# Second attention with the values as weights in four column strips, and one score round issued earlier

**Trace summary.** One profiled execution on the slowest core, in us unless ns is written; L12 is line 12 of the kernel. 1 busy time (PEld: TensorE's weight loads), 2 busy tenths in 40 slices (PEclk: granted clock), 3 DMA queues, 4 the chain that ended last, 5 costly groups with the idle time before them and its releaser, 6 DMA issues.

```text
span 357.2 us, 5796 instructions
## 1 busy us (share of the span) xinstructions
PE 297.6 (83%) x1826; PEld 220.9 (62%) x1834; DVE 255.5 (72%) x653; ACT 130.2 (36%) x231; POOL 111.7 (31%) x89
## 2 busy tenths in 40 slices
PE   0499899798999999999878999758998889774875
PEld 0344344477898898898864555327787677534554
DVE  0679979454567677677879777885367779699893
ACT  1257667222523532532322333453222243321221
POOL 8307999913304224001134111271001211122110
PEclk9999989968999999999999999995699999878676
DMA  7900000000000000200000000000000000000001
GB/s 218 272 1 1 0 0 2 0 0 2 0 2 1 0 0 0 61 0 2 2 0 2 0 0 4 0 0 2 0 2 1 2 2 2 0 1 0 15 15 29
DMA packets 9675, 5.70 MB, mean 16 GB/s; under 512 B 2196, under 2 KB 9143, under 8 KB 9655
## 3 DMA queue, kind: packets, MB, share of 16 engines
q1 hardware_dynamic: 8576, 4.30, 4.6%
q10 hardware_dynamic: 1079, 1.14, 0.9%
HBM read 4.92 MB, written 0.52 MB: 15 GB/s over the span
## 4 chain that ended last, share of the span: by engine, by line
PE 56%; DVE 24%; issue 9%; ACT 6%; DMA 1%; POOL 1%; DVEq 1%; ACTq 1%
PE outs L1433 8%; PE outs L1671 6%; PE ring L1399 3%; PE ring L1402 2%; PE scores L1346 2%; PE scores L1357 2%; PE scores L1354 2%; PE outs L1359 2%; PE ring L1383 2%; PE scores L1348 2%; PE ring L1446 2%; DVE kT_lo L848 2%; PE scores L1653 2%; PE scores L1419 1%; DVE big L932 1%
## 5 line engine op out<-in xcount | busy, mean ns | idle before, releaser
L1671 PE MATMUL outs<-big,pe_room 128*128 128x96 f32 x256 | 36.3, 299 | 2.8 <-ACT pe_room L672 1.9
L364 POOL TENSOR_TENSOR rn<-ssq,mhalf 128x24 f32 (+1 forms) x8 | 33.1, 4162 | 11.7 <-DVE ssq L822 11.7
L1671 PEld LDWEIGHTS outs<-big,pe_room 128*128 128x128 f32 x256 | 33.6, 209 | 4.9 <-ACT pe_room L672 2.5
L865 DVE TENSOR_REDUCE negmax<-ring 128x2 bf16<-128x512 f32 x32 | 22.1, 690 | 17.6 <-PE ring L1402 16.4
L1433 PE MATMUL outs<-big,pe_room 128*128 (+1 forms) x256 | 34.3, 280 | 0.0
L1433 PEld LDWEIGHTS outs<-big,pe_room 128*128 128x128 f32 x256 | 32.0, 197 | 0.5
L672 ACT ACTIVATE pe_room<-scores 128x1024 f32<-128x1024 f32 x16 | 16.3, 1026 | 42.4 <-PE scores L1653 42.4
L368 POOL TENSOR_TENSOR qkn<-big,rn 128x1536 f32<-128x1536 f32 x8 | 22.1, 2762 | 19.8 <-PE ring L1383 19.7
L1115 DVE TENSOR_REDUCE negmax<-ring 128x4 bf16<-128x1024 f32 x16 | 19.6, 1225 | 10.4 <-PE ring L1630 10.2
L553 ACT ACTIVATE qz_hi<-ring 64x512 fp32r<-64x512 f32 x16 | 9.5, 591 | 42.7 <-PE ring L1383 42.6
L1419 PE MATMUL scores<-qz_hi,kT_hi 128*128 128x256 f32 x64 | 24.6, 385 | 0.2 <-DVE mblk L872 0.2
(11 more groups left out here) (263 smaller groups left out, 733.3 us busy)
## 6 DMA issues: line engine op xcount, KB each, us to landing
c_rows<-in_ctx SPq DMA_DIRECT2D x1, 512.0 KB, 4.6
x_rows<-in_x SPq DMA_DIRECT2D x1, 512.0 KB, 5.9
qkn<-in_w SPq DMA_DIRECT2D x1, 512.0 KB, 9.2
wkv_s<-in_wkv SPq DMA_DIRECT2D x1, 512.0 KB, 7.8
out_rows<-x_rows SPq DMA_DIRECT2D x8, 64.0 KB, 1.5
cst<-in_consts ACTq DMA_DIRECT2D x1, 454.0 KB, 7.3
bc<-in_vecs ACTq DMA_DIRECT2D x1, 384.0 KB, 7.1
qkn<-in_qweights SPq DMA_DIRECT2D x1, 384.0 KB, 8.0
```

Of the source, the lines that this page charges most:

```text
L364: nc.gpsimd.tensor_tensor(rn[:, t, :], ssq[:, t, :], mhalf[:, :], ALU.pow).then_inc(normed, 1)
L865: nc.vector.tensor_reduce(negmax[par][:, 2 * pair:2 * pair + 2], R[PAIR_BANK[pair]][:, :].rearrange("p (h n) -> p h n", h=2), axis=AX.X, o ...
L1671: last = mm(O[r // 2][:, (h % 4) * VN:(h % 4 + 1) * VN], probs[r // 2][:, (r % 2) * 4 + 2 * m + e, :], v1[:, t, m, h * V1:h * V1 + VN], st ...
```

**Old kernel.**

| what | value |
|---|---|
| median of 3 runs | 357.27 us |
| the profiled execution's own time | 359.2 us |
| its span | 357.2 us |
| TensorE busy | 297.6 us (83%) |
| VectorE busy | 255.5 us (72%) |
| ScalarE busy | 130.2 us (36%) |
| mixing instructions of the second attention (L1671), TensorE busy | 36.3 us, 256 instructions |
| these run from | 245.0 to 305.6 us |
| mean granted TensorE clock | 0.924 of full speed |

**Computes.**

```python
s_a = jnp.einsum('bhtd,bhkd->bhtk', q_a, k_a)
s_t = jnp.einsum('bhtd,bhkd->bhtk', q_t, k_t) * ratio_g
w = jax.nn.softmax(jnp.concatenate([s_a, s_t], axis=-1) / np.sqrt(HD), axis=-1)
v = jnp.concatenate([v_a, v_t], axis=2)
out = jnp.einsum('bhtk,bhkd->bhtd', w, v)
out = lin(out.transpose(0, 2, 1, 3).reshape(B, T, C), W_o, b_o)
x = out + x
xn = (x - mu) / jnp.sqrt(var + EPS) * gamma[e] + beta[e]
x = jax.nn.relu(lin(xn, W_ffn, b_ffn))
```

**Patch.** The values become the weights: 32 columns per head (16 of values, 16 of ones), each head in one of four 32-partition strips of the output, and the probabilities stream, 128 columns. The output is thus transposed, heads on partitions, denominators beside them. ScalarE copies it to `o_padT`, TensorE transposes it back, and VectorE divides all 8 heads at once (`divide1`). The whole mix of a tile is now one piece, after both exponentials and after the transpose of the next tile's maxima. The next tile's first score round comes ahead of the shifted scores. On VectorE the saving of y and the small moments move behind both maxima, and `z_normalized` of tile `t - 2` moves to the start of tile `t`.

```diff
-        v1 = big2[:, 0:B * 2 * W1].rearrange("p (b c n) -> p b c n", b=B, c=2)
+        v1 = big2[:, 0:4096].rearrange("p (b c h n) -> p b c h n", b=B, c=2, h=H)
+        o_padT = sb("o_padT", [P, 2, P])
...
-            nc.gpsimd.memset(v1[:, :, :, H * V1:W1], 0.0)
-            nc.gpsimd.memset(v1[:, :, :, 0:H * V1].rearrange("p b c (h n) -> p (b c) h n", n=V1)[:, :, :, DH1:V1],
-                             1.0).then_inc(v1_ones, 1)
+            nc.gpsimd.memset(v1.rearrange("p b c h n -> p (b c) h n")[:, :, DH1:2 * DH1], 1.0).then_inc(v1_ones, 1)
...
-                act.wait_ge(C.mixed, count(t - 1, 2 * half + 1, 4))
+                act.wait_ge(C.mixed, count(t - 1, 3, 4))
...
-            def attend1(t, par, behind, bank):
-                exponentials1(t, 0)
-                if behind >= 1:
-                    outT1(t - 1, bank)
-                if behind >= 2:
-                    transposed_z(t - 2, par, bank)
-                exponentials1(t, 1)
+            def save_o(t):
+                act.wait_ge(C.mixed, count(t, 3, 4))
+                act.wait_ge(o_rows_ps, count(t - 1))
+                nc.scalar.activation(o_padT[:, :, :], O[0][:, 0:2 * P], ACT.Copy).then_inc(o_saved, 1)
+
+            def attend1(t):
+                for half in range(2):
+                    exponentials1(t, half)
+                if t >= 1:
+                    outT1(t - 1, O[1])
+                if t >= 2:
+                    transposed_z(t - 2, t % 2, O[1])
+                save_o(t)
...
-            def attend1_vecs(t, par, behind):
-
+            def divide1(t, rows):
+                parts = rows.rearrange("p (e r n) -> p e r n", e=2, r=4)
+                dve.wait_ge(o_rows_ps, count(t))
+                nc.vector.reciprocal(rden[:, :].rearrange("p (e r) -> p e r", e=2), parts[:, :, :, DH1])\
+                    .then_inc(C.rdend, 1)
+                dve.wait_ge(C.rdend, count(t))
+                dve.wait_ge(C.oT_ps, count(t - 1))
+                nc.vector.tensor_tensor(
+                    o_rows[:, 0:P].rearrange("p (r e d) -> p r e d", e=2, d=DH1), parts[:, :, :, 0:DH1],
+                    rden[:, :].rearrange("p (e r) -> p e r", e=2).unsqueeze(3).broadcast_to([P, 2, 4, DH1]),
+                    ALU.mult).then_inc(C.divided, 1)
+
+            def attend1_vecs(t, par):
+
+                if t >= 2:
+                    z_normalized(t - 2, par)
                 maximum1(t + 1, 1 - par, 0)
-                if behind >= 1:
+                if t >= 1:
+                    divide1(t - 1, O[1][:, 0:2 * P])
+                maximum1(t + 1, 1 - par, 1)
+                max_operand1(t + 1, 1 - par)
+                if t >= 1:
                     save_z(t - 1, O[1])
-                if behind >= 2:
+                if t >= 2:
                     x4_biased(t - 2, O[1])
-                if behind >= 1:
+                    x4_added(t - 2)
+                if t >= 1:
                     dve.wait_ge(C.y_ready, count(t - 1))
-                maximum1(t + 1, 1 - par, 1)
-                if behind >= 1:
                     z_sums(t - 1, 1 - par)
-                if behind >= 2:
-                    x4_added(t - 2)
+                if t >= 2:
                     dve.wait_ge(x4_moments, count(t - 2, 1, 5))
-                if behind >= 1:
+                    x4_sums(t - 2, par)
+                if t >= 1:
                     dve.wait_ge(z_moments, count(t - 1, 0, 3))
-                divide(C, t, 0, DH1)
-                max_operand1(t + 1, 1 - par)
-                if behind >= 1:
                     z_mean(t - 1, 1 - par)
-                if behind >= 2:
-                    x4_sums(t - 2, par)
+                if t >= 2:
                     dve.wait_ge(x4_moments, count(t - 2, 2, 5))
-                if behind >= 1:
+                    x4_mean(t - 2, par)
+                if t >= 1:
                     z_variance(t - 1, 1 - par)
-                if behind >= 2:
-                    x4_mean(t - 2, par)
+                if t >= 2:
                     x4_variance(t - 2, par)
-                divide(C, t, 1, DH1)
-                if behind >= 1:
-                    z_normalized(t - 1, 1 - par)
...
+            z_normalized(B - 3, 1)
+            divide1(B - 2, O[1][:, 0:2 * P])
             dve.wait_ge(C.shifted, count(B - 1, 3, 4))
             quantize_rows(0, rows_of_next_to_last)
-            divide(C, B - 1, 0, DH1)
-            divide(C, B - 1, 1, DH1)
+            divide1(B - 1, R[1][:, 2 * P:4 * P])
...
-            def mix1(t, r):
-                if t == 0 and r == 0:
+            def mix1(t):
+
+                if t == 0:
                     pe.wait_ge(rope_sum, 8)
-                if r % 2 == 0:
-                    pe.wait_ge(C.expd, count(t, r // 2, 2))
-                    pe.wait_ge(C.divided, count(t - 1, r // 2, 2))
-                if r == 2 and 1 <= t < B - 1:
+                pe.wait_ge(C.expd, count(t, 1, 2))
+                pe.wait_ge(o_saved, count(t - 1))
+                for e in range(2):
+                    for m in range(2):
+                        for r, rows in enumerate(QUARTERS):
+                            last = mm(O[0][rows, e * P:(e + 1) * P], v1[:, t, m, 2 * r + e, :],
+                                      probs[r // 2][:, (r % 2) * 4 + 2 * m + e, :], start=(m == 0), stop=(m == 1))
+                            if e and m:
+                                last.then_inc(C.mixed, 1)
+
+            def o_transposes(t, rows):
+                pe.wait_ge(o_saved, count(t))
+                if t < B - 1:
                     pe.wait_ge(C.y_ready, count(t - 1))
-                    if t >= 2:
-                        pe.wait_ge(x4_moments, count(t - 2, 0, 5))
+                    pe.wait_ge(x4_moments, count(t - 2, 0, 5))
                 for e in range(2):
-                    h = 2 * r + e
-                    for m in range(2):
-                        last = mm(O[r // 2][:, (h % 4) * VN:(h % 4 + 1) * VN],
-                                  probs[r // 2][:, (r % 2) * 4 + 2 * m + e, :],
-                                  v1[:, t, m, h * V1:h * V1 + VN], start=(m == 0), stop=(m == 1))
-                last.then_inc(C.mixed, 1)
+                    last = nc.tensor.transpose(rows[:, e * P:(e + 1) * P], o_padT[:, e, :], ident)
+                last.then_inc(o_rows_ps, 1)
...
             def attend1_mms(t, par, bank, more):
+                if more:
+                    scores_for_max1(t + 1, 0)
                 shifted_scores1(t, par)
                 if t >= 1:
-                    pe.wait_ge(C.divided, count(t - 1, 1, 2))
+                    o_transposes(t - 1, bank[:, 0:2 * P])
+                if more:
+                    scores_for_max1(t + 1, 1)
+                if t >= 1:
+                    pe.wait_ge(C.divided, count(t - 1))
                 if t >= 2:
                     z_transpose(t - 2, par, bank)
                 if t >= 1:
                     out_transpose1(t - 1, bank)
                 if more:
-                    scores_for_max1(t + 1, 0)
-                mix1(t, 0)
+                    max_transpose1(t + 1, 1 - par)
+                mix1(t)
                 if t >= 1:
                     pe.wait_ge(C.oT_ready, count(t - 1))
                 if t >= 2:
                     last_linear(t - 2, par, bank)
                 if t >= 1:
                     project_out1(t - 1, bank)
-                if more:
-                    scores_for_max1(t + 1, 1)
-                mix1(t, 1)
-                mix1(t, 2)
-                if more:
-                    max_transpose1(t + 1, 1 - par)
-                mix1(t, 3)
```

More of the change, by code:

```diff
@@ L36 @@
 V0 = DH0 + 1
-V1 = DH1 + 1
 W0 = H * V0 + VN - V0
-W1 = H * V1 + VN - V1
 (R_BIAS, R_GAMMA, R_BETA, R_LNXW, R_LNXB, R_LNLW, R_LNLB, R_QS, R_KS, R_BQA, R_BQT, R_BKA, R_BKT,
@@ L168, in build @@
         ctxT = big1[:, 5120:6144]
-        rope_t = [[big2[:, 3440 + 512 * i:3952 + 512 * i] for i in range(4)],
+        rope_t = [[big2[:, 4096 + 512 * i:4608 + 512 * i] for i in range(4)],
                   [big1[:, at:at + 512] for at in (7168, 7680, 5120, 5632)]]
@@ L177, in build @@
         k_bf = wkv_s[:, :].bitcast(BF16).rearrange("p (k n) -> p k n", k=2)
-        x3b = big2[:, 5488:6512].rearrange("p (b d) -> p b d", b=B)
+        x3b = big2[:, 6512:7536].rearrange("p (b d) -> p b d", b=B)
         z_rows = y_rows
@@ L221, in build, with __init__ @@
         class Att:
-            def __init__(self, n, rounds, shifts):
+            def __init__(self, n, rounds, shifts, mixes, halves):
                 self.input_ready = loop_sem(f"{n}_input_ready")
@@ L233, in __init__ @@
                 self.expd = loop_sem(f"{n}_expd", 2)
-                self.mixed = loop_sem(f"{n}_mixed", 4)
-                self.rdend = loop_sem(f"{n}_rdend", 2)
-                self.divided = loop_sem(f"{n}_divided", 2)
+                self.mixed = loop_sem(f"{n}_mixed", mixes)
+                self.rdend = loop_sem(f"{n}_rdend", halves)
```

(65 more changed lines are left out.)

**Effect.** Run time went up by 0.56%.

The changed kernel took 361.41 us (median of 20 runs, 357.17 to 363.69), the kernel before 358.49 us (20 runs, 356.32 to 360.71). The ratio is 1.0056, with a 95% interval of 1.003 to 1.0081: slower by 0.6%. (The ratio leaves out the five slowest of the changed kernel's 20 executions, which its median counts; hence 2.0 us by the ratio and 2.9 us by the medians.)

The account below looks back on a forecast made before the run. The prediction took a 7.7 us cycle through VectorE, TensorE and GpSimd to bound the steady tiles, as long as the period before. Costs of 0.9, 1.0 and 0.5 less 1.4 us made about 1 us longer: 358.3 us, range 351 to 366.

Parts of the forecast that it names:

- The loop: Steady tiles, second attention: maxima, mix, projection, saving of y, moments and normalization follow in a cycle of 7.7 us, the earlier period.
- four normalizations: Normalizations that now lie on the cycle from tile to tile in the second attention: 0.9 us lost.
- The mix: Sixteen products with 32-column weights in four strips on TensorE, estimated at 1.3 us warm, 1.9 us at 1.2 GHz.
- the wait for GpSimd's power: Steady tiles: normalization of z follows its variance at once and must wait for GpSimd, 0.96 us that used to hide.
- the clock in the steady tiles: Second attention's steady tiles: cycle of 7.7 us summed with the mix at its warm 1.3 us; 0.5 us added for the periods.
- The entry: Start of the second attention: tiles 0 and 1 mix at 1.2 GHz, saving perhaps 1 to 2 us; gaps may prolong the low clock.
- The end: Tail of the kernel: second division, save and transposes cost 1.0 us, against 1.4 us gained by an earlier last quantization.
- The sum: Whole kernel: losses of 0.9, 1.0 and 0.5 us less 1.4 us gained, net about 1 us longer.
- The rival ending of the prediction: Second attention: mix 1.0 us, clock recovers, cycle 7.1 us, tiles 0 and 1 gain fully: 351.5 us; chance of faster 0.36.

**Why the prediction was right, and where its terms were off.**

The change made the kernel slower by 0.6% (ratio 1.0056; the medians are 361.41 and 358.49 us). Forecast were 358.3 us against the 357.27 us measured first, slightly slower, with 351 to 366 us as the range; direction and range held.

**The main cause.** Doing the mix of probabilities and values in four column strips cut it from about 4.1 to 1.08 us of TensorE a tile at the full clock, and in the steady tiles nothing of that reached the end. The new order puts the whole mix and the projection behind the transpose of the next tile's maxima, and VectorE takes the maxima after that only behind the saving of that projection (y). Maximum, second score round, maximum, transpose, mix, projection, saving, moments, power, normalization, and the next maximum thus follow one another. The loop takes 7.34 us at the full clock, hardly less than the 7.6 us of a tile before; and TensorE, which waits in it for the two maxima (1.1 and 0.9 us in the tile read), drops to 1.2 GHz in most tiles just ahead of the mix and the linear products, which makes it 8.70 us. Between y of tile 0 and y of tile 5 the kernel lost 5.2 us, 0.87 of it by four normalizations (below). Issuing the two linear products ahead of the mix, with all else as in the change, gave 352.57 us, and steady tiles of 6.67 to 7.0 us. With the strips undone and the new order kept, the mix took 5.07 us longer at the low clock and the tile 13.83 us. The other half of the new order, VectorE saving y only behind both maxima, was not undone by itself.

**The loop was seen before the run, with its terms.** It was summed to 7.7 us at the full clock; measured 7.34. The mix was estimated at 1.3 us, with no row that gave the price directly, and took 1.01 to the next product; the wait for GpSimd's power, taken as 0.96 from variance to normalization, was 0.81. Moving that normalization behind the maximum took 0.7 us off each tile, and the kernel took 355.33 us, with two tiles fewer at the low clock as well.

**The step that was mis-sized: the clock in the steady tiles.** The sum took them at the full clock and allowed only 0.5 us for all periods, with the low clock a risk at the entry. Measured: about 1.36 us for each tile whose mix and linear products ran at 1.2 GHz (mix 1.86 for 1.01 us, linear products and handover 1.19 for 0.75), in four of the five tiles between y of tile 0 and y of tile 5, together some 5.4 us. The full-clock side of this is from the kernel with three more products a tile that nothing reads, put into the two waits: five of its eight mixes ran at the full clock, in place of three, and it took 355.63 us though it did more work. How many tiles fall to the low clock is that of one traced execution (362.28 us, mean clock 0.881); the fastest of the 20, 357.17 us, had a mean clock of 0.907.

**The entry.** Expected gain 1 to 2 us; measured 2.64 us. Tile 0 mixed at the low clock in 1.94 us where it had taken 7.59 us. The forecast also had tile 1 mixing at the low clock before the change; it had not (clock 0.97 from 255 to 262 us), so only tile 0 had a mix at the low clock to save.

**The four normalizations on the loop.** Expected 0.9 us; the normalizations of the next block's rows are in one tile, which took 9.57 us (288.37 to 297.94) against 8.70, so 0.87.

**The end.** Expected 1.0 us lost behind the loop and 1.4 us gained by an earlier quantization. Measured 2.9 us lost from y of tile 6 to the end, and 1.73 gained from y of tile 5 to y of tile 6, where that quantization lies. Of the loss 2.1 us lie before y of tile 7. Up to half of them is the last tile's two transposes, issued behind those of the quantized rows, which wait for VectorE: with their order turned, that stretch was 1.0 us shorter (its clock was 0.65 in place of 0.57, which can be part of it), while the kernel's time (358.62 us) could not be told apart from the changed kernel's. The rest was not isolated; the granted clock from y of tile 6 to y of tile 7 is 0.57 against 0.87 before, and to the end 0.69 against 0.75.

**The sum.** The net of 1 us longer was the sum of four terms (0.9 + 1.0 - 1.4 + 0.5); the gain at the entry was named and then left out of it. With its 1 to 2 us the net would have been between no change and 1 us shorter, so the forecast direction hung on that slip. Against the four terms, the traces have 3.8 us more in the steady tiles (5.22 for 1.4) and 1.6 us more from y of tile 5 on, less 2.64 us at the entry and 0.66 us that had passed before the attention, which no run here ties to the change: 1.0 + 3.8 + 1.6 - 2.6 - 0.7 = 3.1 us, the difference of the spans. The loop as the cause was right; that its total came out near was luck in part. The rival ending of the prediction (mix 1.0 us, a steady clock and a loop of 7.1 us, 351.5 us) had the mix right, the loop 0.2 us short and the clock wrong.

**What to carry to other kernels.**

Before crediting a faster piece of work, write down the cycle from one tile's first instruction to the next tile's through all engines' program orders; work that moves from a spot beside that cycle to a spot on it can give its whole speedup back. The place of one line decided here between 361.4 and 352.6 us: issue the short product that another engine waits for ahead of the long block that none waits for yet. And price the work on the cycle at both levels of the clock: these tiles ran at the full clock before the change and most of them at the low one after it.

**What the runs showed of the hardware.**

Granted clock and busy share do not go together. With the values streaming 32 columns against 128 columns of weights TensorE was busy 13.1 of 13.8 us and the clock stood at 0.50 for three tiles on end, and in the kernel before it was busy 10 us without a break at 0.50 (245 to 255 us); with the linear products ahead of the mix, tiles with TensorE busy 4.75 of 6.6 us had a mean of 0.92:

```profile
266.30:272.90 6.60, 4.75 (x81) 3.36 (x78) 5.13 (x16) 2.95 (x5) 1.07 (x2) 0.92 0.01 4
```

The Trainium skill, TensorE: Matmul & The Clock Gate, section "Part 1: The HAM clock gate", says that the gate is set by how busy the engine has been recently. If busy is what the records count as busy, these runs speak against it; what the chip counts instead no run here isolates.

Sixteen f32 products of 128 columns in four column strips, 32 instructions, took 1.08 us at the full clock and 1.94 us at the low one, 34 and 61 ns an instruction, though each of them lasts 272 and 421 ns by its record. The last linear layer, which streams the same 128 columns against 128 columns of weights, needs 0.16 us an instruction at the full clock (two from 285.81 to 286.14 us in the kernel with three more products): the strips do run together.
